# A post-norm layer with a linear recurrence and an FP4 feed-forward block: who subtracts the low part of two transposed blocks

## The chip, the cores and the metric

One NeuronCore of a Trainium2 chip runs the whole program in one launch. The metric is the device time of one execution in microseconds. The kernel before takes 1510.93 us, the median of 3 runs (1510.59 to 1512.22).

## The reference, cut to what matters

```python
x = L0_attn_x                                   # [32, 512, 256], float32
u = gelu(x @ W_u.T + b_u) * sigmoid(x @ W_g.T + b_g)
s_t = s_{t-1} @ A.T + (u @ Bm.T)_t              # 512 steps
x = layernorm(x + s @ Cm.T + D)
xq = fp4(x)                                     # blocks of 16: grid 0,.5,1,1.5,2,3,4,6 times a scale
h  = silu(xq @ fp4(w_gate).T) * (xq @ fp4(w_up).T)   # 704 wide
x = layernorm(x + fp4(h) @ fp4(w_down).T)
```

Everything is float32. The kernel feeds TensorE with operands of a reduced float32 (F32R), and gets the precision back by splitting an operand in a high part, which is the value rounded to F32R, and a low part, which is what the rounding left over. A product is then the sum of three: high by high, high by low and low by high.

## The kernel before, in words

Time is cut in chunks of 32 steps, so 32 batch rows by 16 chunks give 512 columns that run through the recurrence side by side. `scan_block` computes the gated input and a first pass of the recurrence, `carry_block` joins the chunks, and `tile_block` does the rest. The change is in `tile_block` alone.

A tile is 128 rows (one of 4 column groups at one of 32 steps): 128 tiles. In iteration i each engine works on several tiles at once: `new` is i+4 (state, projection, first norm), `quant` is i+3 (the FP4 rounding of x), `nxt` is i+1 (x is transposed), `mid` is i (gate and up products, silu), `prev` is i-1 (FP4 rounding of h), `old` is i-2 (h is transposed, down products), `late` is i-3 (residual, second norm) and `done` is i-4 (stored). The first and last iterations are written out, those between stand in a hardware loop of 8 iterations, which runs 12 times. In iterations with an even `old`, TensorE also projects the new state to outputs (L1371) and GpSimd adds D to the new rows (L1283); in those with an odd one, TensorE takes a step of the state (L1362) and Vector adds it (L1663). In every fourth iteration, with an even `old` but for one near the end, Scalar and GpSimd split the new state in high and low (S_hi L1511, S_lo L1288).

Every engine runs its own queue in the order written; semaphores join them. The order of one iteration, by the lines that matter:

- TensorE: transposes of two blocks of h (chunks 4 and 5) and of x into PSUM bank HT_B, then of four blocks of h (chunks 0 to 3) into HT_A (all L1345); gate products (L1353); the state step; the minus-identity matmuls (L1448); the projection; the up products (L1353); the down products (L1468, L1471).
- Scalar: hT_hi of chunks 4 and 5 (L1521), S_hi (L1511), the first norm (L1527), xT_hi (L1505), hT_hi of chunks 0 to 3 (L1535), the magnitude of h (L1541), the second norm (L1544), hT_lo (L1550, twice), silu (L1562), squares (L1491), the magnitude of x (L1577).
- Vector: residual (L1609), scaling of h (L1615), xT_lo (L1619), block maxima of x (L1641), two scales (L1645, L154), rounding of h up (L144) and back (L159) with a reciprocal between (L1653), the projected rows (L1629), the state's sum (L1663), h as silu by up (L1668), its maxima (L1671), the rounding of x (L144 and L1683), scales of h.
- GpSimd: D (L1283), S_lo (L1288), the scaling back of x (L1296), of h (L1304, L1308), the scaling of x (L1314), the norms' factors (L1325 to L1331).

The low part of the transposed h is made in three steps. Scalar copies the transposed blocks from PSUM to hT_hi, rounding them. TensorE multiplies hT_hi by minus identity and adds the product to the same PSUM bank, where what the rounding left over remains. Scalar copies that to hT_lo:

```python
for b, chunks in ((HT_B, slice(4, KCH)), (HT_A, slice(0, 4))):
    part = hT_hi[:, chunks, :].rearrange("p c t -> p (c t)")
    pe.matmul(bank[:, b, 0:part.shape[1]], minus_ident[:, :], part, start=False, stop=True, ...).then_inc(hT_rest, 1)
```

`xT_low` in Vector's queue does the same for x in one step: it subtracts xT_hi from the PSUM bank into xT_lo.

Of the kernel before, what the change touches and what calls it, by code (L numbers as in the profile page):

```python
# [18 lines left out]
F32 = mybir.dt.float32  # L19
F32R = mybir.dt.float32r  # L20
ACT = mybir.ActivationFunctionType
ALU = mybir.AluOpType
AX_X = mybir.AxisListType.X

P = 128
# [24 lines left out]
KCH = (INNER + P - 1) // P  # L50
# [11 lines left out]
def need(eng, sem, value):  # L62

    if isinstance(value, int) and value <= 0:
        return
    eng.wait_ge(sem, value)
# [949 lines left out]
def tile_block(nc, allocator, sem, bank, w_pair, r_even, ident, Dbc, A2_hi, A2_lo, CC_hi, CC_lo, x_tok,  # L1016
               last_state, h_q, guT_hi, guT_lo, wdT_hi, wdT_lo, wd_tail, x_rows, out_rows):
    with ExitStack() as stack:
# [20 lines left out]
        hT_hi = sb("hT_hi", [P, KCH, P], F32R)  # L1039
        hT_lo = sb("hT_lo", [P, KCH, P], F32R)  # L1040
# [32 lines left out]
        GU, NS, HT_A, HT_B, Y, FFN = 0, 3, 4, 5, 6, 7  # L1073
# [46 lines left out]
        hT_hi_ready = sem("hT_hi_ready")  # L1120
        hT_rest = sem("hT_rest")
        hT_lo_ready = sem("hT_lo_ready")
        minus_ready = sem("minus_ready")
        ffn_ready = sem("ffn_ready")
        r2_ready = sem("r2_ready")
# [11 lines left out]
        AHEAD, BEHIND = 4, 2  # L1137
        JOIN = BEHIND + 1
# [4 lines left out]
        class Tile:  # L1143
# [33 lines left out]
            @property  # L1177
            def closes(self):

                if self.fixed and self.m == 0:  # L1180
                    return (0, 0) if self.n == 3 else None
                if self.fixed and self.m == PAIRS:
                    return (PAIRS - 1, 1) if self.k == 1 else None
                return {6: (self.m, 0), 2: (self.m - 1, 1)}.get(self.slot)

        def group_cols(g):
            return slice(g * 2 * P, (g + 1) * 2 * P)
# [152 lines left out]
        def _(pe):  # L1340
# [59 lines left out]
            def iteration(m, at):  # L1400
                new, nxt, mid, old = (Tile(m, at, n) for n in (AHEAD, 1, 0, -BEHIND))
                first_down = old.fixed and old.n == 0

                if first_down:
                    project(new)
                if old.live:
                    pe.wait_ge(h_q_ready, old.n + 1)
                    pe.wait_ge(h_tail_ready, old.n + 1)

                    need(pe, hT_lo_ready, 2 * old.n)  # L1410
                    turn(bank[:, HT_B, 0:P], h_q[:, 4 * P:5 * P], True, False)
                    t_ = turn(bank[:, HT_B, P:2 * P], h_q[:, 5 * P:6 * P], False, not nxt.live)
                if nxt.live:
                    pe.wait_ge(x_q_ready, nxt.n + 1)

                    need(pe, xT_lo_ready, nxt.n)
                    for kh in range(HALVES):
                        t_ = turn(bank[:, HT_B, XT_AT + kh * P:XT_AT + (kh + 1) * P],
                                  x_q[:, nxt.parity, kh * P:(kh + 1) * P], kh == 0 and not old.live, kh == HALVES - 1)
                if old.live or nxt.live:  # L1420
                    t_.then_inc(turned_b, 1)
                if old.live:
                    for c in range(4):
                        t_ = turn(bank[:, HT_A, c * P:(c + 1) * P], h_q[:, c * P:(c + 1) * P], c == 0, c == 3)
                    t_.then_inc(turned_a, 1)

                if mid.live:
                    pe.wait_ge(xT_lo_ready, mid.n + 1)
                    if mid.fixed and mid.n == 0:
                        pe.wait_ge(dn_lo_ready, 1)  # L1430

                    need(pe, silu_ready, mid.n)
                    inner_product(mid, 0, 512)

                    need(pe, h_ready, mid.n)
                    inner_product(mid, 512, 1024).then_inc(gate_ready, 1)

                if new.live and (first_down or not new.projects) and new.step is not None:
                    advance(new)

                if old.live:
                    pe.wait_ge(hT_hi_ready, 2 * old.n + 2)
                    if nxt.live:

                        pe.wait_ge(xT_lo_ready, nxt.n + 1)
                    for b, chunks in ((HT_B, slice(4, KCH)), (HT_A, slice(0, 4))):
                        part = hT_hi[:, chunks, :].rearrange("p c t -> p (c t)")
                        pe.matmul(bank[:, b, 0:part.shape[1]], minus_ident[:, :], part, start=False, stop=True,  # L1448
                                  skip_group_check=True).then_inc(hT_rest, 1)

                if new.fixed and new.n == 1:
                    turn_dn()
                if new.projects and not first_down:
                    project(new)
                    if new.step is not None:
                        advance(new)

                if mid.live:

                    inner_product(mid, 1024, 2 * INNER).then_inc(up_ready, 1)  # L1460

                if old.live:
                    pe.wait_ge(hT_lo_ready, 2 * old.n + 2)

                    need(pe, r2_ready, old.n)
                    for c in range(KCH - 1):
                        for i, (a, w) in enumerate(((hT_hi, wdT_hi), (hT_hi, wdT_lo), (hT_lo, wdT_hi))):
                            pe.matmul(bank[:, FFN, 0:DIM], a[:, c, :], w[:, c, :],  # L1468
                                      start=c == 0 and i == 0, stop=False)
                    for a in (hT_hi, hT_lo):  # L1470
                        mm = pe.matmul(bank[:, FFN, 0:DIM], a[:, KCH - 1, :], wd_tail[:, :],  # L1471
                                       start=False, stop=a is hT_lo)
                    mm.then_inc(ffn_ready, 1)
# [4 lines left out]
        def _(act):  # L1478
# [15 lines left out]
            def iteration(m, at):  # L1494
# [49 lines left out]
                    act.activation(row(done), row(done), ACT.Identity,  # L1544
                                   bias=norm[:, before, 1, 1:2], scale=norm[:, before, 1, 0:1]).then_inc(out_ready, 1)
                if old.live:
                    for n, (b, chunks) in enumerate(((HT_B, slice(4, KCH)), (HT_A, slice(0, 4)))):
                        act.wait_ge(hT_rest, 2 * old.n + n + 1)
                        part = hT_lo[:, chunks, :].rearrange("p c t -> p (c t)")
                        act.activation(part, bank[:, b, 0:part.shape[1]], ACT.Copy).then_inc(hT_lo_ready, 1)  # L1550
                if mid.live:
# [34 lines left out]
        def _(dve):  # L1586
# [14 lines left out]

            def iteration(m, at):

                new, quant, nxt, mid, prev, late = (Tile(m, at, n) for n in (AHEAD, AHEAD - 1, 1, 0, -1, -JOIN))
                now = mid.parity
                if late.live:

# [9 lines left out]
                def xT_low():  # L1617
                    dve.wait_ge(xT_hi_ready, nxt.n + 1)
                    dve.tensor_tensor(xT_lo[:, nxt.parity], bank[:, HT_B, XT_AT:512].rearrange("p (c t) -> p c t", t=P),  # L1619
                                      xT_hi[:, nxt.parity].bitcast(F32), ALU.subtract).then_inc(xT_lo_ready, 1)  # L1620
# [16 lines left out]
                    dve.wait_ge(x1_ready, quant.n + 1)  # L1637
                if nxt.live and prev.live:
                    xT_low()
                if quant.live:  # L1640
                    dve.tensor_reduce(x_amax, blocks16(row(quant)), AX_X, ALU.max, apply_absolute_value=True)\  # L1641
                        .then_inc(x_amax_ready, 1)
# [75 lines left out]
```

## Time and profile before

| | |
|---|---|
| median of 3 runs | 1510.93 us |
| the profiled execution | 1508.18 us |
| its span | 1506.4 us |
| busy: TensorE / Vector / Scalar / GpSimd | 1465.8 / 1255.4 / 925.5 / 688.7 us |
| granted TensorE clock, mean | 0.996 |

The page's busy share of TensorE is 97%, of Vector 83%. Matmuls overlap one another in the pipeline, so their durations add up to more than the time in which they start; what one costs is read from one start to the next. In the timelines below, a row gives the start, the duration, the engine, the source line and the operation; a bracket behind it is the idle time of the engine ahead of it and the instruction that ended it. PE is TensorE, PEld its weight loads, DVE Vector, ACT Scalar, POOL GpSimd.

### The profile page before, as it was taken

Reading aid. Unit: us, or ns where it says so; the run is one execution under the profiler, and the core shown is the slowest. Engines: PE = TensorE matmul, PEld = TensorE weight load, DVE = VectorE, ACT = ScalarE, POOL = GpSimd, SP = SyncE. Lnnn points to the kernel's source line nnn. Section 1 sums busy time; section 2 is a strip of 40 time slices with the busy share of each in tenths; the row PEclk is TensorE's granted clock in tenths of the full one; section 3 lists DMA queues with packets and bytes.
Section 4 is the critical chain, followed back from the end, with each engine's and each line's share of the span. In section 5 each row is a group of like instructions: output and inputs, shape, how many; then the busy total and the mean of one; then the engine's idle time right before and its main releaser. Section 6 shows DMA issues by size and latency. Waiting matters only on the chain.

```text
span 1506.4 us, 29279 instructions
## 1 busy us (share of the span) xinstructions
PE 1465.8 (97%) x8498; PEld 1287.0 (85%) x8498; DVE 1255.4 (83%) x2819; ACT 925.5 (61%) x2099; POOL 688.7 (46%) x1178
## 2 busy tenths in 40 slices
PE   7999999999979999999999999999999999999997
PEld 5787888888868999889898988989898898989986
DVE  4676788886469999999989999998999999999985
ACT  4333443443447676777767676777767677777765
POOL 0101010111046656556665656566565656656564
PEclk9999999999999999999999999999999999999999
DMA  7222233233000000000000000000000000000000
GB/s 166 57 59 66 56 76 78 56 81 74 15 11 12 29 25 22 29 22 24 21 28 24 21 28 21 24 21 28 21 24 27 22 24 21 28 21 24 29 22 26
DMA packets 108081, 55.09 MB, mean 37 GB/s; under 512 B 71680, under 2 KB 107776, under 8 KB 108032
## 3 DMA queue, kind: packets, MB, share of 16 engines
q1 hardware_dynamic: 107344, 54.35, 13.9%
q8 instruction: 25, 0.41, 0.1%
q10 hardware_dynamic: 688, 0.13, 0.1%
q14 instruction: 24, 0.20, 0.0%
HBM read 37.69 MB, written 16.78 MB: 36 GB/s over the span
## 4 chain that ended last, share of the span: by engine, by line
DVE 30%; POOL 17%; issue 15%; ACT 8%; PE 1%; POOLq 0%; DVEq 0%; ACTq 0%; DMA 0%
DVE h_q L159 7%; POOL h_q L1308 6%; POOL x_grid L1314 5%; DVE xT_lo L1619 3%; DVE x_tok L1641 3%; POOL h_q L1304 3%; DVE x_tok L144 2%; DVE x_grid L144 2%; POOL x_tok L1329 2%; ACT bank L1577 2%; DVE x_tok L1688 2%; DVE x_first L1615 2%; DVE x_tok L1645 2%; ACT r_even L1527 2%; DVE x_tok L1653 1%
## 5 line engine op out<-in xcount | busy, mean ns | idle before, releaser
L1353 PE MATMUL bank<-guT_hi,xT_hi 128*128 128x512 f32 (+1 forms) x768 | 298.6, 389 | 0.0
L1353 PE MATMUL bank<-guT_hi,xT_lo 128*128 128x512 f32 (+1 forms) x768 | 287.5, 374 | 0.0
L1353 PE MATMUL bank<-guT_lo,xT_hi 128*128 128x512 f32 (+1 forms) x768 | 286.3, 373 | 0.0
L1304 POOL TENSOR_TENSOR h_q<-h_q,x_tok 128x64 f32<-128x64 f32 x128 | 37.7, 294 | 368.4 <-DVE h_q L159 368.4
L364 POOL TENSOR_TENSOR r_even<-r_even,Dbc 128x1024 f32 (+1 forms) x16 | 41.3, 2580 | 335.2 <-DMA r_even<-in_L_attn_x_dram 335.2
L1308 POOL TENSOR_TENSOR h_q<-h_q,x_tok 128x704 f32<-128x704 f32 x128 | 178.5, 1395 | 10.0
L1468 PE MATMUL bank<-wdT_hi,hT_hi 128*128 128x256 f32 x640 | 180.8, 283 | 2.2 <-ACT hT_lo L1550 2.0
L1468 PE MATMUL bank<-wdT_hi,hT_lo 128*128 128x256 f32 x640 | 181.0, 283 | 0.0
L1468 PE MATMUL bank<-wdT_lo,hT_hi 128*128 128x256 f32 x640 | 180.8, 283 | 0.0
L1353 PEld LDWEIGHTS bank<-guT_lo,xT_hi 128*128 128x128 f32 x768 | 144.8, 189 | 21.9
L1353 PEld LDWEIGHTS bank<-guT_hi,xT_lo 128*128 128x128 f32 x768 | 144.1, 188 | 21.8
L1353 PEld LDWEIGHTS bank<-guT_hi,xT_hi 128*128 128x128 f32 x768 | 144.7, 188 | 18.1
L556 ACT ACTIVATE u<-bank,bias_u 128x512 f32<-128x512 f32 x64 | 44.2, 690 | 176.7 <-PE bank L381 170.7
L1491 ACT ACTIVATE squares<-r_even,x_tok 128x256 bf16 (+1 forms) x248 | 128.3, 517 | 25.8 <-ACT squares L1491 12.3
L1521 ACT ACTIVATE hT_hi<-bank 128x256 fp32r<-128x256 f32 x128 | 49.4, 386 | 133.5 <-POOL x_tok L1331 130.2
L1550 ACT ACTIVATE hT_lo<-bank 128x256 fp32r<-128x256 f32 (+1 forms) x256 | 111.6, 491 | 27.7 <-PE bank L1448 27.7
L1345 PE MATMUL bank<-ident,h_q 128*128 128x128 f32 x768 | 126.3, 274 | 1.5 <-POOL h_q L1308 1.2
L1468 PEld LDWEIGHTS bank<-wdT_hi,hT_hi 128*128 128x128 f32 x640 | 121.5, 190 | 3.5 <-ACT hT_lo L1550 3.4
L1577 ACT ACTIVATE bank<-x_grid 128x256 f32<-128x256 f32 x128 | 49.7, 388 | 118.3 <-POOL x_grid L1314 118.2
L1468 PEld LDWEIGHTS bank<-wdT_hi,hT_lo 128*128 128x128 f32 x640 | 122.2, 191 | 0.0
L1468 PEld LDWEIGHTS bank<-wdT_lo,hT_hi 128*128 128x128 f32 x640 | 121.8, 190 | 0.0
L1296 POOL TENSOR_TENSOR x_q<-x_q,x_tok 128x256 f32<-128x256 f32 x128 | 100.7, 786 | 5.5 <-DVE x_q L1683 2.5
(243 smaller groups left out, 4327.9 us busy)
## 6 DMA issues: line engine op xcount, KB each, us to landing
out_dram<-r_even SPq DMA_DIRECT2D x124, 128.0 KB, 1.7
x_tok<-in_L_attn_x_dram SPq DMA_DIRECT2D x116, 128.0 KB, 3.1
r_even<-in_L_attn_x_dram SPq DMA_DIRECT2D x16, 512.0 KB, 4.3
r_even<-in_L_attn_x_dram SPq DMA_DIRECT2D x60, 128.0 KB, 2.1
w_pair<-in_L_attn_x_dram SPq DMA_DIRECT2D x12, 128.0 KB, 5.2
w_all<-in_L_ffn_w_gate_dram SPq DMA_DIRECT2D x1, 640.0 KB, 5.6
w_all<-in_L_ffn_w_up_dram SPq DMA_DIRECT2D x1, 640.0 KB, 6.2
x_first<-in_L_attn_x_dram SPq DMA_DIRECT2D x4, 128.0 KB, 2.2
```

The source lines that it names most:

```text
L144: dve.scalar_tensor_tensor(grid, mag, STEP_MIN, grid, ALU.max, ALU.add).then_inc(ready, 1)
L159: dve.scalar_tensor_tensor(mag, mag, STEP_MIN, grid, ALU.max, ALU.subtract, reverse1=True).then_inc(ready, 1)
L1296: pool.tensor_tensor(blocks16(x_q[:, rescaled.parity, :]), blocks16(x_q[:, rescaled.parity, :]), spread(x_unit[:, rescaled.parity, :], P, ...
L1304: pool.tensor_tensor(blocks16(h_q[:, INNER:KCH * P]), blocks16(h_mag[:, INNER - KLAST:INNER]), spread(h_unit[:, prev.parity, (INNER - KLAS ...
L1308: pool.tensor_tensor(blocks16(h_mag), blocks16(h_mag), spread(h_unit[:, prev.parity, :], P, INNER), ALU.mult).then_inc(h_q_ready, 1)
L1314: pool.tensor_tensor(blocks16(x_grid), blocks16(row(quant)), spread(x_inv, P, DIM), ALU.mult).then_inc(x_scaled, 1)
L1345: return pe.matmul(out, block, ident[:, :], start=first, stop=last, is_transpose=True)
L1353: mm = pe.matmul(flat[:, a:b], x[:, kh, :], w[:, kh, a:b], start=i == 0, stop=i == len(todo) - 1)
L1468: pe.matmul(bank[:, FFN, 0:DIM], a[:, c, :], w[:, c, :], start=c == 0 and i == 0, stop=False)
L1491: act.activation(squares[:, :], x, ACT.Square, bias=sums[:, now, which:which + 1], scale=-float(DIM), accum_out=var[:, now, which:which + ...
L1550: act.activation(part, bank[:, b, 0:part.shape[1]], ACT.Copy).then_inc(hT_lo_ready, 1)
L1577: act.activation(x_mag, x_grid, ACT.Abs, scale=ROUND).then_inc(x_mag_ready, 1)
```

## The change

For tiles of even number, the low part of chunks 4 and 5 of the transposed h is made as xT_lo is: Vector subtracts hT_hi from the PSUM bank HT_B into hT_lo, right behind xT_lo. TensorE's minus-identity matmul of those two chunks and Scalar's copy of them fall away in these tiles. Chunks 0 to 3, and all chunks of odd tiles, stay as they were. A new semaphore, `hT_tail_ready`, tells TensorE that Vector has subtracted: TensorE waits for it ahead of the down products of the even tile and ahead of the next tile's transposes, which overwrite the bank. The counts of the older semaphores follow: three low parts by Scalar for two tiles in place of four.

```diff
@@ tile_block
+        hT_tail_ready = sem("hT_tail_ready")
+
+        def rest_parts(t):
+
+            both = ((HT_B, slice(4, KCH)), (HT_A, slice(0, 4)))
+            return both if t.parity else both[1:]
+
+        def rests(t):
+            return 3 * t.count + t.parity
@@ tensor, before the transposes of old's h
-                    need(pe, hT_lo_ready, 2 * old.n)
+                    if old.parity == 0:
+                        need(pe, hT_lo_ready, rests(old))
+                    else:
+                        pe.wait_ge(hT_tail_ready, old.count + 1)
@@ tensor, minus identity
-                    for b, chunks in ((HT_B, slice(4, KCH)), (HT_A, slice(0, 4))):
+                    for b, chunks in rest_parts(old):
@@ tensor, before the down products
-                    pe.wait_ge(hT_lo_ready, 2 * old.n + 2)
+                    pe.wait_ge(hT_lo_ready, rests(old) + len(rest_parts(old)))
+                    if old.parity == 0:
+                        pe.wait_ge(hT_tail_ready, old.count + 1)
@@ scalar
-                    for n, (b, chunks) in enumerate(((HT_B, slice(4, KCH)), (HT_A, slice(0, 4)))):
-                        act.wait_ge(hT_rest, 2 * old.n + n + 1)
+                    for n, (b, chunks) in enumerate(rest_parts(old)):
+                        act.wait_ge(hT_rest, rests(old) + n + 1)
@@ vector, between xT_low() and the reduction of x
+                if old.live and old.parity == 0:
+                    dve.wait_ge(hT_hi_ready, 2 * old.n + 1)
+                    dve.tensor_tensor(hT_lo[:, 4:KCH, :], bank[:, HT_B, 0:2 * P].rearrange("p (c t) -> p c t", t=P),
+                                      hT_hi[:, 4:KCH, :].bitcast(F32), ALU.subtract).then_inc(hT_tail_ready, 1)
```

## Rows read from the trace of the kernel before

**Rows 1.** Windows, eight tiles: us; busy us of PE, PEld, DVE, ACT, POOL; clock; DMA.

```profile
896.41:962.46 66.05, 65.75 (x410) 59.33 (x410) 59.95 (x149) 47.12 (x114) 39.81 (x71) 1.00 0.07 24
```

**Rows 2.** Waits, 450 to 1440 us: total us, times, longest.

```profile
DVE xT_lo L1619 <- ACT xT_hi L1505: 10.5, 31, 0.3
...
POOL r_even L1283 <- issue: 4.0, 11, 0.4
```

**Rows 3.** Timeline, one odd tile: start, us, engine, line, operation, [idle before, releaser].

```profile
901.56 0.85 DVE L159 SCALAR_TENSOR_TENSOR h_q<-h_q,x_tok 128x704 f32<-128x704 f32 x1
...
902.49 0.29 POOL L1304 TENSOR_TENSOR h_q<-h_q,x_tok 128x64 f32<-128x64 f32 x1 [2.31 <-DVE h_q L159]
...
904.22 0.62 POOL L1314 TENSOR_TENSOR x_grid<-r_even,x_tok 128x256 f32<-128x256 f32 x1
...
904.87 0.39 ACT L1577 ACTIVATE bank<-x_grid 128x256 f32<-128x256 f32 x1 [1.12 <-POOL x_grid L1314]
...
905.29 0.43 DVE L144 SCALAR_TENSOR_TENSOR x_grid<-bank,x_grid 128x256 f32<-128x256 f32 x1 [0.18 <-ACT bank L1577]
...
909.56 0.85 DVE L159 SCALAR_TENSOR_TENSOR h_q<-h_q,x_first 128x704 f32<-128x704 f32 x1
```

**Rows 4.** Timeline of Vector: L159 of the tiles around.

```profile
893.57 0.85 DVE L159 SCALAR_TENSOR_TENSOR h_q<-h_q,x_first 128x704 f32<-128x704 f32 x1
...
918.38 0.84 DVE L159 SCALAR_TENSOR_TENSOR h_q<-h_q,x_tok 128x704 f32<-128x704 f32 x1
...
926.36 0.85 DVE L159 SCALAR_TENSOR_TENSOR h_q<-h_q,x_first 128x704 f32<-128x704 f32 x1
...
934.68 0.85 DVE L159 SCALAR_TENSOR_TENSOR h_q<-h_q,x_tok 128x704 f32<-128x704 f32 x1
```

**Rows 5.** Timeline of Vector and Scalar, an ordinary even tile.

```profile
899.62 0.41 DVE L1619 TENSOR_TENSOR xT_lo<-bank,xT_hi 128x256 fp32r<-128x256 f32 x1
...
899.76 0.80 ACT L1541 ACTIVATE h_q<-x_tok 128x704 f32<-128x704 f32 x1
...
899.95 0.40 DVE L1641 TENSOR_REDUCE x_tok<-r_even 128x16 f32 x1
...
900.39 0.17 DVE L1645 TENSOR_SCALAR x_tok<-x_tok 128x16 f32<-128x16 f32 x1
...
900.59 0.89 DVE L144 SCALAR_TENSOR_TENSOR x_tok<-h_q,x_tok 128x704 f32<-128x704 f32 x1
```

**Rows 6.** Timeline of Vector and GpSimd, an even tile with the state split.

```profile
916.00 0.42 DVE L1619 TENSOR_TENSOR xT_lo<-bank,xT_hi 128x256 fp32r<-128x256 f32 x1 [0.34 <-ACT xT_hi L1505]
...
916.76 0.63 POOL L1296 TENSOR_TENSOR x_q<-x_q,x_tok 128x256 f32<-128x256 f32 x1
...
916.78 0.64 DVE L1645 TENSOR_SCALAR x_tok<-x_tok 128x16 f32<-128x16 f32 x1
...
917.41 0.88 DVE L144 SCALAR_TENSOR_TENSOR x_tok<-h_q,x_tok 128x704 f32<-128x704 f32 x1
```

**Rows 7.** Timeline of Vector, the first tile of a loop pass.

```profile
932.77 0.41 DVE L1619 TENSOR_TENSOR xT_lo<-bank,xT_hi 128x256 fp32r<-128x256 f32 x1
...
933.71 0.89 DVE L144 SCALAR_TENSOR_TENSOR x_tok<-h_q,x_tok 128x704 f32<-128x704 f32 x1
```

**Rows 8.** Timeline of TensorE, an odd tile's start and the even tile after.

```profile
905.06 0.38 PE L1345 MATMUL bank<-ident,h_q 128*128 128x128 f32 x2
...
912.85 0.38 PE L1345 MATMUL bank<-ident,h_q 128*128 128x128 f32 x2
...
916.26 0.39 PE L1353 MATMUL bank<-guT_hi,xT_lo 128*128 128x512 f32 x1
...
916.56 0.59 PE L1448 MATMUL bank<-hT_hi,minus_ident 128*128 128x256 f32 x2
...
916.99 0.40 PE L1371 MATMUL bank<-CC_hi,S_hi 128*128 128x512 f32 x1
...
921.46 0.38 PE L1345 MATMUL bank<-ident,h_q 128*128 128x128 f32 x2
```

More of the change, by code:

```diff
@@ L1602, in iteration @@
             def iteration(m, at):
-                new, quant, nxt, mid, prev, late = (Tile(m, at, n) for n in (AHEAD, AHEAD - 1, 1, 0, -1, -JOIN))
+                new, quant, nxt, mid, prev, old, late = (Tile(m, at, n) for n in (
+                    AHEAD, AHEAD - 1, 1, 0, -1, -BEHIND, -JOIN))
                 now = mid.parity
```

## The prediction

> **What bounds the kernel now.** I read the windows first, then the waits, then the timeline of Vector, GpSimd and Scalar side by side, and TensorE's timeline last. All of it concerns the tile phase, the later two thirds of the span; the change touches nothing before it.
>
> The window of eight tiles [rows 1] says that TensorE is busy for 65.75 of 66.05 us, Vector for 59.95, Scalar for 47.1 and GpSimd for 39.8, at full granted clock. Read alone it would make TensorE the bound. The timeline says otherwise. Follow one pass of the quantised h [rows 3]. Vector's second rounding of h (L159) starts at 901.56 and ends at 902.41; GpSimd's first scaling (L1304), which had been idle for 2.31 us, starts at 902.49, released by it. GpSimd goes on in order to the scaling of x (L1314) at 904.22, until 904.84. Scalar's magnitude (L1577), idle for 1.12 us, starts at 904.87 and ends at 905.26; Vector's first rounding of x (L144, into x_grid), idle for 0.18 us, starts at 905.29. From there Vector runs its queue in order to the next L159, at 909.56. So there is a ring: Vector's L159, GpSimd, Scalar, Vector's x work, the scaling of h (L1615), the low part of xT (L1619), the reduction of x (L1641), two tiny scalings (L1645, L154), the first rounding of h (L144 again), a reciprocal, and L159. No TensorE instruction stands in it. From L159 to L159 it takes 8.00 us in this odd tile, 7.99 in the even tile before (893.57 to 901.56), 8.82 in the next even one (909.56 to 918.38), 7.98 (926.36) and 8.32 (934.68) [rows 3, 4].
>
> TensorE's transposes start at 905.06, 912.85 and 921.46 [rows 8]: 7.79 us for an odd tile and 8.61 for an even one, 16.40 a pair. Four such pairs are 65.6 us, under the 66.05 of the window, and even this 8.61 holds waiting: ahead of the minus-identity pair there are 0.30 us (916.26 to 916.56), and the pair waits for L1619 (ends 916.42) [rows 6]. So TensorE is nearly full and still the follower; the ring sets the pace.
>
> **The change, part by part.** It concerns the 64 even tiles; odd ones keep their work.
>
> TensorE loses one minus-identity matmul of 256 columns per even tile. The pair of 256 and 512 columns takes 0.43 us, 916.56 to 916.99 [rows 8]; a third of the columns is 0.14 us. TensorE then waits that much longer for the ring. I cost it at nothing.
>
> Scalar loses one 256-column read out of PSUM per even tile. Scalar's step in the ring is L1577, ahead of which it idles for 1.12 us [rows 3], and the removed read stands behind L1541 and ahead of that idle time. Nothing in the ring comes sooner. Nothing again.
>
> Vector gains one 128x256 subtraction (PSUM minus SBUF into SBUF) between L1619 and L1641, inside the stretch that it runs in order. It is the same form as L1619, which holds the queue for 0.33 us: 899.62 to 899.95 [rows 5]. As bounds, the full duration of L1619 is 0.41 us, which is the upper end. For the lower, L144 takes 0.89 us for 704 columns and L1645 0.17 for 16 [rows 5]: (0.89 - 0.17) / 688 is 1.05 ns a column, 0.27 for 256. A gain is excluded, as the instruction is new in a queue that runs in order. I take 0.33, of the same form.
>
> Its own wait (hT_hi_ready) is for Scalar's copy of the last two blocks, done ahead of xT_hi in Scalar's queue, so before L1619 even starts: no cost. TensorE's two new waits (hT_tail_ready, before the down products and before the next odd tile's transposes) look at a subtraction that ends about 0.7 us after L1619 starts, some 916.75 in the tile of [rows 8], while at 916.99 TensorE only starts the projection, ahead of the down products [rows 8]: no cost.
>
> Behind the subtraction on Vector stand L1641, L1645, L154, L144 and L159, and for L159 waits GpSimd, for that Scalar, for that Vector: its 0.33 us goes once round unless something in between has slack. There are three kinds of even tile.
>
> 1. Ordinary. L144 starts 0.97 us after L1619 [rows 5]: 900.59, where Scalar's magnitude of h (L1541, 899.76 + 0.80) ends at 900.56. In the tile of [rows 7] the same distance is 0.94 us, so Vector's own work needs 0.94 and Scalar gives 0.03 of slack. After: 0.94 + 0.33 = 1.27 in place of 0.97, so +0.30.
>
> 2. The first tile of a loop pass (932.77 to 933.71) [rows 7]: 0.94 to 1.27, +0.33. There are 11 by the waits of GpSimd's L1283 [rows 2].
>
> 3. Tiles in which Scalar also splits the new state. They show themselves by Vector waiting for xT_hi at L1619, 31 times [rows 2]; one of these, near the end, is an odd tile, which leaves 30. Here L1645 takes 0.64 us instead of 0.17, 916.78 to 917.42 [rows 5, 6], and L144 starts 1.41 us after L1619. GpSimd's L1296 starts at 916.76 and ends at 917.39: L1645 ends 0.03 after it. I read this as Vector held until GpSimd is through. Then the subtraction moves L1645 from 0.78 to 1.11 us after L1619, still before GpSimd's end at 1.39, and L144 starts where it did: 0.94 + 0.33 = 1.27 is under 1.41. Cost 0.
>
> The Trainium skill bears on that reading ("SBUF — State Buffer", section "Who interferes with whom"): a Vector tensor_scalar in a two-port mode and a GpSimd instruction exclude each other for a whole instruction, whoever came first, while a Vector instruction with at most one SBUF input and a tensor_reduce don't contend. By it the third kind costs 0, since neither the subtraction nor L1641 would hold L1296 up; by the row alone, which shows only that the two end together, it could as well be the full 0.33.
>
> Of 64 even tiles 30 are of the third kind. Of the other 34 the last two have no x left to quantise, and Vector waits there for Scalar; I take 0. That leaves 32: 11 x 0.33 + 21 x 0.30 = 3.6 + 6.3 = 9.9 us.
>
> The profiled execution took 1508.18 us, 1506.4 of span and 1.8 around it; the sum makes it 1518.1. The median of the runs shown is 1510.93, 2.75 us above the profiled one, and becomes 1520.8; I forecast 1521.
>
> **The rivals.**
>
> A. TensorE is the bound after all. For it: 65.75 of 66.05 us busy [rows 1]. Against it: the ring closes without it, and TensorE waits for L1619. The place is the minus-identity pair of even tiles; the price 0.14 us x 64 = 9.0 us; it decides if the ring has 0.33 us to give in each even tile. Time 1502.
> The Trainium skill ("Perfetto Trace Analysis", section "Identifying the Most-Contended Engine") warns that the matmul's busy share says little and takes the weight loads' share instead; here that is 59.33 of 66.05, 90%, a little under Vector's 59.95, so by it this rival loses its only support.
>
> B. The hold of L1645 moves along with it. The 0.47 us would then belong to the tile's state split and not to the end of L1296 and the third kind pays 0.33 too: 30 x 0.33 = 9.9 more, 1531. For it: 916.76 and 916.78 are starts so close that the cause isn't certain, and L1296 may itself be stretched by a neighbour. Against it: L1645 ends right at L1296's end.
>
> C. The subtraction is hidden. Vector does idle in the ring, 0.18 us ahead of L144 in [rows 3]. If some of it could absorb the subtraction, the result is no change, 1511. Against it: that idle time lies behind L159 and is measured from it, so it moves with it. The change would have to be hidden in all 32 tiles to come to nothing.
>
> D. A price of the subtraction other than 0.33: at 0.27 the sum is 32 x 0.06 = 1.9 less (1519), at 0.41 it is 32 x 0.08 = 2.6 more (1523.4), and then the third kind stays under its 1.41 (0.94 + 0.41 = 1.35). This is the likeliest case's own range, 1518 to 1524.
>
> **How the numbers follow.** The forecast has 0.74, B 0.12 (half-way cases among it), A 0.07, C 0.07. A measurement of this kernel can tell about 0.2%, 3 us, from no change, so same is 1508 to 1514. Faster 0.07 (A); same 0.07 (C); slower 0.86 (forecast and B). The range leaves A and C out and reaches to B: 1515 to 1531.
>
> **What would show it.** Right: L1619 to L144 grows from 0.97 to about 1.27 in ordinary even tiles and from 0.94 to 1.27 in a loop's first, L159 to L159 from 7.99 to 8.29 and 8.32 to 8.65; in tiles of the third kind it stays at 1.41 and 8.82, with L1645 about 0.3 us shorter than 0.64; odd tiles stay at 8.0; TensorE's wait ahead of its remaining minus-identity matmul grows, and its busy share falls. Wrong: if L159 to L159 stays under 8.1 in ordinary even tiles (C), if eight tiles take less than 66.05 us (A), or if tiles of the third kind go to 9.15 (B).

## The result, and the profile after

The medians are of 7 runs each; three of the seven of before are those that the forecast started from (median 1510.93). Three stretches of each profiled execution, cut at Vector's first and last L159, tell where the time went ("ring" is the stretch from the first to the last, 127 intervals):

| kernel | time, us (median) | ratio to before [interval] | up to first L159 | ring | after last L159 | span |
|---|---|---|---|---|---|---|
| before | 1507.74 | | 448.45 | 1043.45 | 14.49 | 1506.4 |
| after | 1516.88 | 1.0062 [1.0049, 1.0074] | 449.11 | 1050.66 | 15.63 | 1515.4 |

The change costs 0.62%, about 9.3 us of 1507.74. The spans differ by 9.0: 0.7 ahead of the first tile, 7.2 in the ring, 1.1 behind it.

In the code after, the low part of xT is L1634 (was L1619), the new subtraction L1657, the reduction of x L1660 (L1641), the tiny scaling L1664 (L1645), the scaling of h L1630 (L1615), GpSimd's scaling of x_q L1305 (L1296) and its row times D L1292 (L1283).

The ordinary even tile that answers to [rows 5], Vector, and below it one row of Scalar (start, duration, engine, line, operation):

```profile
897.62 0.84 DVE L159 SCALAR_TENSOR_TENSOR h_q<-h_q,x_first 128x704 f32<-128x704 f32 x1
...
903.66 0.41 DVE L1634 TENSOR_TENSOR xT_lo<-bank,xT_hi 128x256 fp32r<-128x256 f32 x1
903.99 0.41 DVE L1657 TENSOR_TENSOR hT_lo<-bank,hT_hi 128x256 fp32r<-128x256 f32 x1
904.32 0.40 DVE L1660 TENSOR_REDUCE x_tok<-r_even 128x16 f32 x1
904.76 0.17 DVE L1664 TENSOR_SCALAR x_tok<-x_tok 128x16 f32<-128x16 f32 x1
...
904.92 0.89 DVE L144 SCALAR_TENSOR_TENSOR x_tok<-h_q,x_tok 128x704 f32<-128x704 f32 x1
...
905.89 0.85 DVE L159 SCALAR_TENSOR_TENSOR h_q<-h_q,x_tok 128x704 f32<-128x704 f32 x1
...
903.79 0.80 ACT L1555 ACTIVATE h_q<-x_tok 128x704 f32<-128x704 f32 x1
```

The subtraction holds the queue for 0.33 us (903.99 to 904.32). L144 now starts 1.26 us after the low part of xT, where it was 0.97, and 0.33 after Scalar's magnitude ends (904.59): it no longer waits for Scalar, but for Vector's own queue. From L159 to L159 it is 8.27 in place of 7.99.

The tile with the state split that answers to [rows 6], Vector and GpSimd:

```profile
920.29 0.42 DVE L1634 TENSOR_TENSOR xT_lo<-bank,xT_hi 128x256 fp32r<-128x256 f32 x1 [0.33 <-ACT xT_hi L1519]
920.63 0.41 DVE L1657 TENSOR_TENSOR hT_lo<-bank,hT_hi 128x256 fp32r<-128x256 f32 x1
...
921.41 0.31 DVE L1664 TENSOR_SCALAR x_tok<-x_tok 128x16 f32<-128x16 f32 x1
...
921.71 0.88 DVE L144 SCALAR_TENSOR_TENSOR x_tok<-h_q,x_tok 128x704 f32<-128x704 f32 x1
...
921.07 0.61 POOL L1305 TENSOR_TENSOR x_q<-x_q,x_tok 128x256 f32<-128x256 f32 x1
```

The subtraction is there, and L144 still starts 1.42 us after the low part of xT (1.41 before). The tiny scaling has paid: it starts 0.34 us later and takes 0.31 in place of 0.64, and ends with GpSimd's instruction again (921.72 and 921.68). That Vector's instruction waits until GpSimd's is through is called a hold from here on.

The first tile of a loop pass that answers to [rows 7], Vector: 1.26 us in place of 0.94.

```profile
937.05 0.41 DVE L1634 TENSOR_TENSOR xT_lo<-bank,xT_hi 128x256 fp32r<-128x256 f32 x1
...
938.31 0.88 DVE L144 SCALAR_TENSOR_TENSOR x_tok<-h_q,x_tok 128x704 f32<-128x704 f32 x1
```

The same eight tiles as in [rows 1] (windows, from L159 to L159: us; busy us of PE, PEld, DVE, ACT, POOL; clock; DMA), one line of the waits from 450 to 1440 us (total us, times, longest), and the page's busy times and chain by engine:

```profile
897.62:964.16 66.54, 65.67 (x406) 58.93 (x405) 60.20 (x154) 45.99 (x112) 39.71 (x70) 1.00 0.07 24
...
PE bank L1460 <- DVE xT_lo L1634: 11.5, 40, 0.3
...
PE 1466.5 (97%) x8434; PEld 1282.0 (85%) x8434; DVE 1260.6 (83%) x2883; ACT 907.6 (60%) x2035; POOL 685.8 (45%) x1178
...
DVE 32%; POOL 16%; issue 15%; ACT 7%; PE 1%; POOLq 1%; DVEq 0%; ACTq 0%
```

Eight tiles take 66.54 us in place of 66.05. TensorE is busy for 98.7% of them (99.5% before), and waits for the low part of xT 40 times, 11.5 us in all (12 times and 3.4 us before, below). On the chain that ended last it has 1%. No wait of TensorE in the profile is put down to the new subtraction (L1657). The line of the waits of before, for the same stretch:

```profile
PE bank L1448 <- DVE xT_lo L1619: 3.4, 12, 0.3
```

### The profile page after: what moved, and what is told of

The parts are those of the page before. It is cut to its first block, busy times and chain, and to the rows that moved or that the text cites. A ratio compares the mean times of both kernels' runs of the same rounds, so it can differ in the third digit from the quotient of the medians.

```text
span 1515.4 us, 29224 instructions
## 1 busy us (share of the span) xinstructions
PE 1466.5 (97%) x8434; PEld 1282.0 (85%) x8434; DVE 1260.6 (83%) x2883; ACT 907.6 (60%) x2035; POOL 685.8 (45%) x1178
## 4 chain that ended last, share of the span: by engine, by line
DVE 32%; POOL 16%; issue 15%; ACT 7%; PE 1%; POOLq 1%; DVEq 0%; ACTq 0%
DVE h_q L159 7%; POOL h_q L1317 5%; POOL x_grid L1323 5%; DVE x_tok L144 4%; DVE x_tok L1660 3%; DVE xT_lo L1634 3%; POOL h_q L1313 3%; DVE x_grid L144 2%; POOL x_tok L1338 2%; ACT bank L1591 2%; DVE x_tok L1707 2%; DVE x_first L1630 2%; ACT r_even L1541 2%; DVE hT_lo L1657 1%; DVE x_tok L154 1%
## 5 line engine op out<-in xcount | busy, mean ns | idle before, releaser
L144 DVE SCALAR_TENSOR_TENSOR x_grid<-bank,x_grid 128x256 f32<-128x256 f32 x128 | 54.4, 425 | 70.7 <-ACT bank L1591 70.6
L1305 POOL TENSOR_TENSOR x_q<-x_q,x_tok 128x256 f32<-128x256 f32 x128 | 100.5, 785 | 5.9 <-DVE x_q L1702 2.5
```

Of the source, the lines that this page charges most:

```text
L144: dve.scalar_tensor_tensor(grid, mag, STEP_MIN, grid, ALU.max, ALU.add).then_inc(ready, 1)
L1305: pool.tensor_tensor(blocks16(x_q[:, rescaled.parity, :]), blocks16(x_q[:, rescaled.parity, :]), spread(x_unit[:, rescaled.parity, :], P, ...
```

## The experiments

Time and stretches of every run, as in the table above:

| run | ratio to before [interval] | up to first L159 | ring | after last L159 |
|---|---|---|---|---|
| e1_late_sub | 1.0000 [0.9987, 1.0012] | 447.88 | 1043.30 | 15.17 |
| e2_no_sub | 1.0007 [0.9995, 1.0018] | 445.63 | 1043.29 | 15.34 |
| e6_two_subs | 1.0154 [1.0132, 1.0177] | 453.01 | 1065.31 | 13.82 |
| e3_early_hinv | 1.0048 [1.0032, 1.0065] | 447.78 | 1049.97 | 15.24 |
| e4_sub_early_hinv | 1.0067 [1.0051, 1.0082] | 446.67 | 1053.14 | 15.57 |
| e7_hinv_pool_wait | 0.9992 [0.9980, 1.0004] | 444.36 | 1041.90 | 14.33 |
| e8_late_hinv_pool_wait | 0.9998 [0.9987, 1.0009] | 443.47 | 1042.41 | 15.82 |
| e9_pool_wait | 0.9990 [0.9978, 1.0002] | 444.75 | 1042.10 | 15.24 |
| e10_hinv_d_wait | 1.0065 [1.0052, 1.0079] | 447.73 | 1053.47 | 14.45 |
| e11_late_hinv_d_wait | 1.0055 [1.0041, 1.0068] | 447.15 | 1051.77 | 15.41 |
| e12_d_wait | 1.0092 [1.0079, 1.0105] | 447.88 | 1055.79 | 14.42 |

The theory: the subtraction's place in Vector's queue, inside the ring, makes the whole cost, and what TensorE and Scalar are spared is worth nothing. The rivals: the cost comes from the new waits of TensorE, or from the operation wherever it stands; or the spared matmul is worth something that the subtraction hides.

### The subtraction elsewhere, and left out

e1_late_sub, the after kernel with the subtraction taken from behind the low part of xT and put behind the state's sum, ahead of h's product. TensorE's wait for it, not shown in the cut below, goes from ahead of all down products to ahead of those of the fifth chunk:

```diff
-                if old.live and old.parity == 0:
-                    dve.wait_ge(hT_hi_ready, 2 * old.n + 1)
-                    dve.tensor_tensor(hT_lo[:, 4:KCH, :], ...
...
+                if old.live and old.parity == 0:
+                    dve.wait_ge(hT_hi_ready, 2 * old.n + 1)
+                    dve.tensor_tensor(hT_lo[:, 4:KCH, :], ...
```

> The changed kernel with Vector's subtraction moved behind the state's sum and ahead of the product h, so behind L159; TensorE waits for it only ahead of the fifth chunk's down products. Ring theory: the subtraction now falls into the 0.54 to 0.70 us that Vector idles ahead of the rounding of x, behind L159, so L159 to L159 is 7.99, 8.32 and 8.82 us in even tiles as before the change, and the time is that of the kernel before (ratio 1.000, within 0.002). Rival: what costs is Vector's added time or the new waits, wherever they stand: about 9 us more than before (ratio 1.006). Rival A: TensorE's lost matmul counts as soon as the subtraction is hidden: 9 us less than before (0.994).

e2_no_sub, the after kernel without it and without TensorE's two waits for it. The low part of the two blocks is not made in even tiles: the buffer starts with zeros, and the down products of an even tile multiply what is left in it. The cut:

```diff
-                    dve.tensor_tensor(hT_lo[:, 4:KCH, :], ...
+            for c in range(4, KCH):
+                dve.tensor_scalar(hT_lo[:, c, :], ident[:, :], 0.0, None, ALU.mult)...
```

> The removals alone: in even tiles no minus-identity matmul and no read by Scalar for the last two blocks, and no subtraction by Vector either, so the low part of these blocks is left out of the result (a stale one is multiplied). Ring theory: neither engine's work stands in the ring, so the time is that of the kernel before (ratio 1.000, within 0.002), and TensorE waits longer ahead of its remaining minus-identity matmul. Rival A (TensorE sets the pace): 64 x 0.14 = 9 us less (0.994).

Both give the time of before and its ring within 0.2 us (1043.30 and 1043.29 against 1043.45). The sum hides differences that cancel: in both runs the last three intervals are 0.8 us shorter in all (taken up again below), and one odd tile ahead of the loop, in which Scalar waits for a store to land, is 0.5 and 0.8 us longer. The kinds of tile tell it better: the intervals of ordinary even tiles, of first tiles of a loop pass and of split tiles behind the first are those of before within 0.005 us on the mean, in both runs. In e1 the same subtraction, 64 times at a mean of 0.42 us, runs where Vector waited for TensorE before h's product. Timeline of Vector, e1, behind the L159 of an ordinary even tile:

```profile
902.79 0.42 DVE L1682 TENSOR_TENSOR hT_lo<-bank,hT_hi 128x256 fp32r<-128x256 f32 x1
903.35 0.89 DVE L1687 TENSOR_TENSOR x_first<-bank,x_first 128x704 f32<-128x704 f32 x1
```

In the kernel before there were 0.52 us of idle time ahead of that product, ended by TensorE (902.78 to 903.30):

```profile
903.30 0.89 DVE L1668 TENSOR_TENSOR x_first<-bank,x_first 128x704 f32<-128x704 f32 x1 [0.52 <-PE bank L1353]
```

So the operation itself costs nothing there; its place makes the cost. e2 settles the other side: with one matmul and one Scalar read fewer in each even tile, and nothing put in their place, the time is that of before.

### A second subtraction

e6_two_subs, the after kernel with one more of the same, into a buffer that nothing reads, in the loop's 48 even tiles. No engine waits for it; two waits of its own are cut out below, and in the row it starts 0.34 us after the low part of xT, without idle time:

```diff
+                if old.live and old.parity == 0 and not old.fixed:
+                    ...
+                    dve.tensor_tensor(x_first[:, 3, :]..., bank[:, HT_B, 0:2 * P]..., hT_hi[:, 4:KCH, :].bitcast(F32), ALU.subtract)
                 if old.live and old.parity == 0:
```

> The changed kernel with a second subtraction of the same shape, into a buffer that nothing reads, ahead of the first one, in the 48 even tiles that run inside the loop (24 with the state split, 24 without). Nothing is left out. The theory of the hold: Vector's own work from the low part of xT to the first rounding of h is 0.94 us, each subtraction adds 0.33, so two make 1.60. The 24 tiles without the split pay 0.33 once more. In the 24 with the split the rounding of h cannot start before 1.41 (the end of GpSimd's instruction), 1.60 is past it: they pay 0.19, and L1664 falls from 0.31 back to about 0.17 us. Sum 24 x 0.33 + 24 x 0.19 = 12.5 us over the changed kernel, a ratio to the kernel before of about 1.0145. Rival, the hold belongs to the split and moves along with the work ahead of it: 0.33 in all 48 tiles, 15.8 us over the changed kernel, a ratio of about 1.0167, with 1.75 us from the low part of xT to the rounding in tiles with the split. If the hold could absorb any amount: 7.9 us, 1.0115.

The time alone can't choose (its interval holds 1.0145 and 1.0167). The tiles can. Timeline of Vector and GpSimd, e6, a tile with the state split (L1663 is the first subtraction, L1670 the tiny scaling):

```profile
862.93 0.42 DVE L1634 TENSOR_TENSOR xT_lo<-bank,xT_hi 128x256 fp32r<-128x256 f32 x1 [0.44 <-ACT xT_hi L1519]
863.27 0.41 DVE L1658 TENSOR_TENSOR x_first<-bank,hT_hi 128x256 fp32r<-128x256 f32 x1
863.60 0.41 DVE L1663 TENSOR_TENSOR hT_lo<-bank,hT_hi 128x256 fp32r<-128x256 f32 x1
...
864.37 0.17 DVE L1670 TENSOR_SCALAR x_tok<-x_tok 128x16 f32<-128x16 f32 x1
...
864.53 0.88 DVE L144 SCALAR_TENSOR_TENSOR x_tok<-h_q,x_tok 128x704 f32<-128x704 f32 x1
...
863.59 0.62 POOL L1305 TENSOR_TENSOR x_q<-x_q,x_tok 128x256 f32<-128x256 f32 x1
```

L1634 to L144 is 1.60 us, the 0.94 + 0.66 of the theory of the hold and not the rival's 1.75. GpSimd's instruction ends at 864.21, before the tiny scaling starts, which is back at 0.17. Over the after kernel the 24 tiles without the split pay 0.33 each, though TensorE has no new wait, which leaves nothing for the rival of the waits; 12 of those with it 0.19, and the other 12 some 0.29 (the first 0.56): their L1634 starts 0.10 later behind Scalar's xT_hi (0.44 of waiting in the row above, 0.33 in the after kernel), which the theory did not have. With the odd tile that waits for a store to land (0.83 more) and 0.18 less in the first interval that makes about the ring's 14.65 us.

### Shortening the ring elsewhere

If the ring sets the pace, taking work out of it ought to gain. The two operations that scale h's steps and take their reciprocal (0.34 us on Vector) stand behind the rounding of x, though their inputs are there before it.

```diff
+                if mid.live:
+                    dve.wait_ge(h_amax_ready, mid.n + 1)
+                    unit(dve, h_unit[:, mid.parity, :], h_amax, h_scales)
+                    ...
+                    dve.reciprocal(h_inv, h_unit[:, mid.parity, :]).then_inc(h_inv_ready, 1)
                 if quant.live:
                     dve.wait_ge(x_mag_ready, quant.n + 1)
                     round_up(dve, x_grid, x_mag, x_rounded)
...
-                    unit(dve, h_unit[:, mid.parity, :], h_amax, h_scales)
...
-                    dve.reciprocal(h_inv, h_unit[:, mid.parity, :]).then_inc(h_inv_ready, 1)
```

e3_early_hinv is the kernel before with this, e4_sub_early_hinv the after kernel with it.

> The kernel before with two small operations of Vector, the scale of h and its reciprocal, moved ahead of the rounding of x, into the 0.2 to 0.6 us in which Vector waits for Scalar there. They hold Vector for 0.46 us of the ring, so where that wait is long enough the ring falls to about 7.55 us, under TensorE's 7.80 and 8.45, and TensorE becomes the bound: 16.25 us a pair in place of 16.3 to 16.5. In tiles with the state split the ring runs by Scalar's queue and stays at 8.82, so those pairs stay near 16.4. Eight tiles: 2 x 16.25 + 2 x 16.4 = 65.3 in place of 66.05, over 15 groups 11 us less (ratio 0.9925, 0.990 to 0.996). Rival: TensorE is the bound already, so nothing is won (1.000).

> The changed kernel with the same two operations moved. Ring theory: with the ring under TensorE's time in ordinary even tiles the subtraction is paid out of slack (8.27 - 0.46 = 7.8 us against TensorE's 8.3) and TensorE's lost matmul counts: a pair takes 16.1 us, and 16.4 with the state split. The change then makes the kernel faster by 3 to 6 us against the same kernel without it, and both together are 14 to 17 us under the kernel before (ratio 0.990, 0.987 to 0.993). Rival: Vector's added time costs whatever the ring: 9 us more than the kernel with the two operations moved alone (0.999).

Both missed, and to the other side. Timeline of Vector and GpSimd, e3, an ordinary even tile and the odd tile behind it:

```profile
901.06 0.74 POOL L1283 TENSOR_TENSOR r_even<-r_even,Dbc 128x256 f32 x1
901.35 1.19 DVE L1615 SCALAR_TENSOR_TENSOR x_tok<-x_tok 128x704 f32<-128x704 f32 x1
...
909.50 0.62 POOL L1296 TENSOR_TENSOR x_q<-x_q,x_tok 128x256 f32<-128x256 f32 x1 [0.45 <-DVE x_q L1687]
909.67 1.19 DVE L1615 SCALAR_TENSOR_TENSOR x_first<-x_first,x_tok 128x704 f32<-128x704 f32 x1
```

The scaling of h starts earlier, and now lies on top of a GpSimd instruction that began before it. It takes 1.19 us in place of 0.91, and ends 0.74 after that instruction's end (901.80 to 902.54, 910.12 to 910.86). In even tiles this eats what was saved (L159 to L159 is 7.99 again); in the odd tiles behind ordinary even ones, where Vector waits for TensorE ahead of the moved operations anyway, it is a loss (8.27 in place of 8.00 on the mean). In e4 the ordinary even tile is 0.3 longer (8.28) and the odd one behind it 8.0 again, so the subtraction adds little to e3: ring +3.2.

I first took L1296 for the holder in both kinds, and let it wait until the scaling of h is done: e9_pool_wait is the kernel before with that alone, e7_hinv_pool_wait is e3 with it, e8_late_hinv_pool_wait has e1's late subtraction too.

```diff
                     pool.wait_ge(x_grid_ready, rescaled.n + 1)
+                    if prev.live:
+                        pool.wait_ge(h_scaled, prev.n + 1)
                     pool.tensor_tensor(blocks16(x_q[:, rescaled.parity, :]), ...
```

> The kernel before with the scaling of h's steps and their reciprocal moved ahead of the rounding of x on Vector (as in the run with the early reciprocal), and GpSimd's L1296 made to wait until Vector's scaling of h (L1615) is done. Nothing is left out. Theory of the shared port: in the run without this wait the 0.34 us that the move saves went into L1615, which lay on top of L1296 and took 1.19 in place of 0.91. With the wait it is 0.91 again, the ring of even tiles falls to between 7.65 and 7.86 us (7.86 if Scalar's copies then set it), and TensorE, 16.25 us a pair of tiles, becomes the bound: 0 to 11 us less than the kernel before, ratio 0.993 to 1.000. Rival, odd tiles lose as much as even ones gain, because the moved operations wait there for TensorE (8.13 on the mean against 8.01): ratio 1.002 to 1.005, as without the wait.

> The changed kernel with the subtraction moved behind the state's sum (where it cost nothing), the scaling of h's steps and the reciprocal moved ahead of the rounding of x, and GpSimd's wait for the scaling of h. Nothing is left out. If the ring is shortened by the two last edits and TensorE becomes the bound, this gains what the same kernel without the subtraction gains and up to 0.14 us more in an even tile, for the matmul that it has less: ratio 0.987 to 1.000. If the ring stays the bound, it equals the kernel without the subtraction within 0.2%. Rival, the subtraction behind the state's sum now delays Vector's next tile: 0.33 us in 32 even tiles, 10 us more.

> The kernel before with one edit: GpSimd's L1296 waits until Vector's scaling of h (L1615) is done. Nothing is left out. Theory of the shared port: L1615 falls from 1.13 to about 0.91 us in a loop pass's first tile, which takes 0.2 us off the ring in 11 or 12 tiles, 2 to 3 us, ratio 0.998; in tiles with the state split the wait moves L1296 later and its end may move the first rounding of h with it (0 to 0.3 us in 30 tiles, up to 9 us more, ratio up to 1.006). Rival, the durations have another cause and L1615 stays at 1.13: no change in these tiles.

In e7 odd tiles came back (8.02 on the mean, 8.03 before), but ordinary even ones stayed at 7.98. Timeline of GpSimd and Vector, e7, such a tile (L1617 is the scaling of h, L1298 the scaling of x_q):

```profile
893.78 0.74 POOL L1283 TENSOR_TENSOR r_even<-r_even,Dbc 128x256 f32 x1
894.07 1.20 DVE L1617 SCALAR_TENSOR_TENSOR x_tok<-x_tok 128x704 f32<-128x704 f32 x1
...
895.41 0.62 POOL L1298 TENSOR_TENSOR x_q<-x_q,x_tok 128x256 f32<-128x256 f32 x1 [0.89 <-DVE x_tok L1617]
```

With L1298 out of the way the scaling still takes 1.20, and ends 0.75 after L1283. So L1283 is the holder in even tiles, and my reading was wrong there; e9's miss says the same (the scaling in a loop pass's first tile stays at 1.13). The kernel before has this distance too: 0.74 in the ordinary tile of [rows 5] (898.95 to 899.69), 0.75 in that of [rows 7] (932.10 to 932.85). The rows of the ordinary tile, before:

```profile
898.21 0.74 POOL L1283 TENSOR_TENSOR r_even<-r_even,Dbc 128x256 f32 x1
898.78 0.91 DVE L1615 SCALAR_TENSOR_TENSOR x_tok<-x_tok 128x704 f32<-128x704 f32 x1
```

L1283 follows GpSimd's chain behind L159, in order: 5.38 us from L159's start to L1283's end in before (893.57 to 898.95) and in e7 (889.14 to 894.52). In an even tile the ring thus has two branches of nearly the same length, and shortening the one alone gains nothing. e8 matches e7: a late subtraction costs nothing here either.

The Trainium skill ("SBUF — State Buffer", "Who interferes with whom") has a Vector instruction with two SBUF inputs and a GpSimd instruction that reads SBUF shut each other out, by order of issue; the five distances of 0.74 to 0.75 us so far agree.

The next three let L1283 wait for the scaling of h, in tiles without the state split: e12_d_wait is the kernel before with that alone, e10_hinv_d_wait is e3 with it, e11_late_hinv_d_wait has the late subtraction too.

```diff
                     pool.wait_ge(x_loaded[new.k], 16 * new.m)
+                    if prev.live and new.closes is None:
+                        pool.wait_ge(h_scaled, prev.n + 1)
                     pool.tensor_tensor(row(new), row(new), Dbc[:, :], ALU.add)...
```

> The kernel before with the scaling of h's steps and their reciprocal moved ahead of the rounding of x on Vector, and GpSimd's L1283 (the row of x times D) made to wait, in tiles without the state split, until Vector's scaling of h (L1615) is done. Nothing is left out. Theory: L1615 takes 1.20 instead of 0.91 when it starts while L1283 is running (894.07 against 893.78 to 894.52 in the run with the early reciprocal and the wait ahead of L1296), so it is L1283 and not L1296 that held it. With L1283 behind it, L1615 is 0.91 again and the ring of an ordinary even tile falls from 7.99 to between 7.65 and 7.86 us. TensorE then has 16.25 us a pair in place of the ring's 16.41 as its bound; 32 even tiles by 0.13 to 0.34 gives 4 to 11 us less if odd tiles keep 8.01, ratio 0.993 to 0.997. Rival: Vector then waits for TensorE in odd tiles ahead of h's product, as in the run with the early reciprocal alone (8.13 in place of 8.01), and gives it back: ratio 0.999 to 1.003.

> The changed kernel with the subtraction moved behind the state's sum, the scaling of h's steps and the reciprocal moved ahead of the rounding of x, and GpSimd's L1283 waiting for Vector's scaling of h. Nothing is left out. If the shorter ring makes TensorE the bound, the matmul of 0.14 us that is gone from 64 even tiles is worth something here for the first time: up to 9 us less than the same kernel without the subtraction, ratio to the kernel before 0.987 to 0.997. If the ring is still the bound, it equals that kernel within 0.2%.

> The kernel before with one edit: GpSimd's L1283 waits, in tiles without the state split, until Vector's scaling of h (L1615) is done. Nothing is left out. Theory: L1615 in a loop pass's first tile falls from 1.13 to 0.91 us, which takes 0.2 us off the ring of 11 tiles; in ordinary even tiles, where L1615 takes 0.91 already, nothing changes: 2 us less, ratio 0.998 to 1.000. Rival, the row of x comes late for Vector's sum and delays it: slower by what the wait ahead of that sum shows.

All three missed the gain. Timeline of Vector and GpSimd, e12, an ordinary even tile (L1285 is the row times D, L1298 the scaling of x_q):

```profile
903.15 0.89 DVE L1617 SCALAR_TENSOR_TENSOR x_tok<-x_tok 128x704 f32<-128x704 f32 x1
...
904.73 0.33 DVE L1647 TENSOR_SCALAR x_tok<-x_tok 128x16 f32<-128x16 f32 x1
...
905.05 1.32 DVE L144 SCALAR_TENSOR_TENSOR x_tok<-h_q,x_tok 128x704 f32<-128x704 f32 x1
...
904.29 0.74 POOL L1285 TENSOR_TENSOR r_even<-r_even,Dbc 128x256 f32 x1 [1.71 <-DVE x_tok L1617]
904.99 0.63 POOL L1298 TENSOR_TENSOR x_q<-x_q,x_tok 128x256 f32<-128x256 f32 x1
```

The scaling of h is free (0.89), which confirms the holder, but the two GpSimd instructions now lie on what follows: the tiny scaling takes 0.33 and ends 0.03 after L1285, the rounding of h takes 1.32 in place of 0.89 and ends 0.75 after L1298. The tile goes from 7.99 to 8.52. In e10 and e11 it is 8.31 and 8.30. The hold moved; none of these versions beats the kernel before by more than its interval.

## Why the prediction came out, step by step

The forecast was 9.9 us on top, from the ring. By the intervals from L159 to L159, after minus before:

| tiles | predicted, us each | measured, us each | measured sum |
|---|---|---|---|
| 21 ordinary even | +0.30 | +0.28 in the loop (12), +0.24 outside (9) | +5.55 |
| 11 first of a loop pass | +0.33 | +0.32 | +3.48 |
| 30 even with the state split | 0 | -0.015 (29), +0.34 (the first) | -0.10 |
| last intervals | 0 | -0.62, -0.17, 0 | -0.80 |
| 62 odd | 0 | -0.015 | -0.92 |
| sum | +9.9 | | +7.2 |

- **The ring is the bound, TensorE follows.** Confirmed by e1 and e2 together: the same work of TensorE and Scalar spared, the subtraction outside the ring or absent, no change. One reading on the way was loose: the 0.30 us ahead of the minus-identity pair run from start to start, and the matmuls of that form ahead of it start 0.23 apart (916.03 to 916.26), so 0.07 of it is waiting; no term hangs on it. Rival A is gone with e2's 1.0007, rival C with 8.27 in an ordinary tile.
- **The price, 0.33.** It is 903.99 to 904.32 in the row, and 0.32 in the first tiles of a loop pass. Behind it, 0.30 for the ordinary tile was slightly high: L1634 to L144 grew by 0.29 in the tile shown, by 0.26 outside the loop, where L144 had begun 1.01 after the low part of xT (536.58 to 537.59) and not 0.97. The prediction had taken the slack behind Scalar from one tile, 0.03, for all 21.
- **The third kind, 0.** Confirmed, with the shortened tiny scaling that was named as the sign (0.64 to 0.31), and from the other side by e6, where the hold's 0.47 us are used up and the second subtraction costs the 0.19 beyond. Rival B falls: 8.81, not 9.15. The one exception, the first such tile, waits 0.83 us for Scalar's xT_hi instead of 0.34. That goes with the clock: in a stretch of it the granted clock was 0.50, the lower of the two levels (1.2 GHz), and 1.00 before, so that the projection's six matmuls ahead of the transposes held TensorE for 2.70 us (450.44 to 453.14) in place of 1.45 (449.78 to 451.23). The windows, after and then before:

```profile
450.23:453.65 3.42, 3.21 (x9) 2.56 (x10) 2.94 (x8) 1.45 (x4) 3.18 (x8) 0.50 0.01 2
```

```profile
449.57:452.99 3.42, 3.21 (x18) 2.71 (x19) 2.94 (x8) 1.49 (x5) 3.19 (x8) 1.00 0.01 2
```

- **The removed work and the waits of TensorE, nothing.** As predicted where x is still quantised; TensorE's wait for the low part of xT grew from 3.4 to 11.5 us and its busy share fell. Not so in the last tiles.
- **What failed: the terms set to nothing, in the last tiles above all.** The prediction saw that Vector waits for Scalar there and took 0 for the subtraction, but not that Scalar's spared copy stands in the queue that it waits for. In the last three intervals all seven profiles without that matmul and copy (after, e1, e2, e4, e6, e8, e11) take 0.77 to 0.85 us less than before, and the five that keep them are within 0.06 of it: there the spared work is worth 0.8 us. In the after kernel 0.17 of it comes in the last interval but one, where Scalar's copies of the low part take 0.60 us in place of 0.88 and the silu behind them starts sooner. The other 0.62 comes in the last, where GpSimd's last step of the norm's factors takes 0.19 us in place of 0.85: before, it began 0.09 us after Vector's scaling of h and ended 0.05 after its end; after, it begins 0.13 ahead of it. Vector and GpSimd, before and then after:

```profile
1488.42 0.89 DVE L1615 SCALAR_TENSOR_TENSOR x_tok<-x_tok 128x704 f32<-128x704 f32 x1
1488.51 0.85 POOL L1331 TENSOR_TENSOR x_tok<-x_tok 128x2 f32<-128x2 f32 x1
```

```profile
1497.10 0.89 DVE L1630 SCALAR_TENSOR_TENSOR x_tok<-x_tok 128x704 f32<-128x704 f32 x1
1496.97 0.19 POOL L1340 TENSOR_TENSOR x_tok<-x_tok 128x2 f32<-128x2 f32 x1
```

- **The sum, and where luck came in.** The ring grew by 2.7 us less than the sum: 0.8 at its end, 1.4 in odd and split tiles, and 0.9 in ordinary and loop-first tiles, less the 0.3 of the one exception. Of the 1.4, 0.12 is the odd tile that waits for a store; the rest is 0.013 to 0.015 us a tile, for which I have no cause (behind ordinary even tiles e6 has it too, with 0.017; e1 and e2 have 0.002 and 0.004). The span grew by 9.0 nevertheless, by the 1.8 us ahead of and behind the ring, which the sum didn't have. The first stretch lies between 443.5 and 453.0 us over all profiles, with or without the subtraction. The last goes with the clock: seven profiles with a mean granted clock of 0.63 to 0.74 in it, among them e2, e3 and e9 that have no subtraction, need 15.2 to 15.8 us, and five with 0.78 to 0.92, among them e6 with two, need 13.8 to 14.5 (e1, with 0.81 and 15.17, departs; there a subtraction stands behind the last L159). So nothing shows that the 1.8 us belong to the change, and that the total came nearer to the forecast than its ring did is luck; by the interval the change costs 7.4 to 11.2 us, and the ring's 7.2 lies just under its lower end. Of the 4.1 us between the forecast's 1521 and the measured 1516.88, 3.2 are the median of before, 1510.93 of three runs then and 1507.74 of seven now.
- **What the prediction's picture of the ring lacked:** the branch from L159 through GpSimd's L1283 to the scaling of h. It did not matter here, since the subtraction stands behind the point where the two branches meet. It is why e3, e4, e7 and e9 missed; e10 to e12 missed because the hold moved on to the next instructions.

## What to carry to other kernels

An engine that is 99.5% busy need not be the bound: follow the releasers from one instruction back to the same instruction a tile later, and see who is not in that loop; work moved off the busy engine into the loop costs its full length wherever the loop has no slack. The same operation can be free some instructions further on, in front of a wait, so look for such a place before giving a change up. Before shortening one branch of such a ring, look for a second one of the same length, and for instructions of other engines whose duration follows from who started first.

## What the runs showed of the hardware

A Vector operation over 704 columns with both inputs in SBUF that starts while one of the two GpSimd instructions shown (L1283, L1296) is running, and is held by it, ends 0.74 to 0.75 us after it, whichever of the two that is; the scaling of h takes 0.89 us in e12, where neither lies under it, and 1.19 to 1.20 in e3 and e7, where it comes second. It goes the other way too: a GpSimd step that takes 0.19 us ahead of the scaling takes 0.85 when it starts 0.09 behind its start. The hold of the tiny scaling, which ends 0.03 to 0.04 us after GpSimd's instruction, can absorb work put ahead of it: 0.33 us of subtraction cost nothing in 29 tiles.

At the end of the run the clock differs between the two profiles. Windows of the last 11.4 us, after and then before (columns as above):

```profile
1504.00:1509.00 5.00, 3.66 (x15) 3.18 (x16) 0.00 (x0) 3.14 (x8) 1.07 (x4) 0.60 0.10 31
1509.00:1515.40 6.40, 1.11 (x6) 0.81 (x4) 0.43 (x2) 1.20 (x3) 1.07 (x4) 0.50 0.12 41
```

```profile
1495.00:1500.00 5.00, 3.59 (x21) 2.87 (x20) 0.43 (x2) 2.81 (x7) 1.38 (x5) 0.84 0.09 28
1500.00:1506.40 6.40, 1.08 (x10) 0.87 (x8) 0.43 (x2) 1.80 (x4) 1.53 (x6) 0.77 0.13 42
```

The granted clock is 0.50 in the last window of after, the lower of its two levels, and 0.77 in that of before, a mean over both. In the window ahead of it TensorE was busy for nearly the same time, 3.66 and 3.59 us. This goes with 1.1 us at the end of the run; the run with two subtractions ended in 13.8 us, so the subtraction does not decide it.
